# A graph network with two sweeps over the adjacency matrix: slots and adds of the first sweep placed by a list of its work, and the last diagonal block multiplied by halves of its rows

### What is the reference?

```python
# layer 0
d_inv_sqrt = rsqrt(sum(adj, axis=1) + 1e-6)
support = x @ weight
x = layernorm(x + d_inv_sqrt[:, None] * (adj + eye) * d_inv_sqrt[None, :] @ support)
# layer 1
agg = adj @ x
msg = relu(agg @ W_msg.T + b_msg)
x = layernorm(x + gru_cell(msg, x, W_ih, W_hh, b_ih, b_hh))
```

### What was edited?

The old rule that gives each unit its slot is replaced by a list: the program that builds the kernel steps through the work of SyncE, TensorE and VectorE, always taking next what is ready to begin first by a table of durations (in units of one load), and from that fixes each load's slot, the place of each transfer of `xt`, and the sum after which VectorE adds each group (`add_after`). The last eight units may take any of the 15 slots; before they took slots 4 to 11. Afterwards the slots are renamed, so that those freed first are the ones that the second sweep needs first. The order of the units and of the products is unchanged. The last burst of four products is done by halves of its rows: half 1 of all four units, half 0 of two, the turn of block 15, half 0 of the other two; VectorE adds each half by itself, and the turns, `hi` tiles and normalizations of blocks 15 and 14 are put in another order. The groups' banks are counted so that the last group has banks 2 and 3.

```diff
--- before.py
+++ after.py
@@ -74,36 +74,113 @@
 
 
 
-    free = {s: 0.0 for s in range(15)}
-    held, count = {}, {s: 0 for s in range(15)}
-    slot_of1, before1, loads1 = [], [], []
-    come, pe_at = 0.0, 0.0
-    left_at = {}
+    LANDS, REUSE = 0.93, 0.6
+    SUM, SUM_LOW, SUM_FIRST, FOLD, ADD = 0.92, 1.0, 0.8, 0.5, 0.52
+    PRODUCT, SELF, DEGREES, SUPPORT, FEATURE, EVICT, MARGIN = 1.38, 0.72, 0.68, 0.72, 1.9, 0.56, 0.8
+    stage_first, stage_of = {}, []
     for P in range(NP):
-        for t in stage_units(P):
+        stage_first[P] = len(stage_of)
+        stage_of += [P] * len(stage_units(P))
+    xt_after = {stage_first[P] + len(stage_units(P)) // 2: P + 1 for P in range(NP - 1)}
+    xt_after[2] = 0
+    own_first = {P: min(n for n in range(NT1) if stage_of[n] == P and T1[n][0] == P) for P in range(NP)}
+    pe_work = [("support", 0)]
+    for P in range(NP):
+        pe_work += [("product", t) for t in before_degrees[P]] + [("degrees", P)]
+        pe_work += [("product", t) for t in after_degrees[P]] + [("features", P)]
+        pe_work += [("support", P + 1)] * (P + 1 < NP) + [("product", t) for t in burst[P]]
+    landed, summed, multiplied, left, folded, featured, xt_there, supported = {}, {}, {}, {}, {}, {}, {}, {}
+    holder, slot_of1, before1, add_after, ended_groups = {}, [], [], {}, {}
+    now = {"sp": 0.8, "pe": 0.0, "dve": 0.0}
+    at_pe, at_sum, xt_next, to_fold = 0, 0, None, None
+    while at_pe < len(pe_work) or at_sum < NT1:
+        ready = []
+        if xt_next is not None:
+            if xt_next == 0 or xt_next - 1 in supported:
+                ready.append((max(now["sp"], supported.get(xt_next - 1, 0) + REUSE), 3, "xt", xt_next))
+        elif len(slot_of1) < NT1:
+            frees = []
+            for s in range(15):
+                m = holder.get(s)
+                if m is None:
+                    frees.append((0.0, s))
+                elif m in summed and (T1[m] in multiplied or not early_unit(*T1[m])):
+                    frees.append((max(summed[m], multiplied.get(T1[m], 0)) + REUSE, s))
+            if frees:
+                t, s = min(frees)
+                ready.append((max(now["sp"], t), 3, "load", s))
+        if at_pe < len(pe_work):
+            kind, of = pe_work[at_pe]
+            if kind == "product":
+                g = group_of[of]
+                needs = [landed.get(at1[of])] + [left.get(g - 2)] * (g >= 2 and groups[g][1][0] == of)
+            else:
+                needs = [{"support": xt_there, "degrees": folded, "features": featured}[kind].get(of)]
+            if None not in needs:
+                ready.append((max([now["pe"]] + needs), 2, kind, of))
+        if to_fold is not None:
+            ready.append((now["dve"], -1, "fold", to_fold))
+        elif at_sum in landed:
+            ready.append((max(now["dve"], landed[at_sum]), 1, "sum", at_sum))
+        ready += [(max(now["dve"], t), 0, "add", g) for g, t in ended_groups.items()]
+        begin, _, kind, of = min(ready)
+        at_pe += kind in ("product", "degrees", "features", "support")
+        if kind == "load":
             n = len(slot_of1)
-            slots = range(4, 12) if n >= NT1 - 8 else range(15)
-            s = min(slots, key=lambda s: free[s])
-            slot_of1.append(s)
-            before1.append(held.get(s))
-            count[s] += 1
-            loads1.append(count[s])
-            held[s] = n
-            come = max(come + 1, free[s] + 2.5)
-            if t in stage_products(P):
-                pe_at = max(pe_at, come + (8 if t in after_degrees[P] and t[0] == P else 0)) + 1.4
-                free[s] = pe_at
-                left_at[group_of[t]] = pe_at
-            else:
-                free[s] = 1e9 if kept_unit(*t) else come + 1
-        pe_at = max(pe_at, come + 3)
-        for t in burst[P]:
-            pe_at += 1.4
-            free[slot_of1[at1[t]]] = pe_at
-            left_at[group_of[t]] = pe_at
-    add_after = {g: min(NT1 - 1, max(int(left_at[g]) + 3, max(at1[t] for t in groups[g][1]))) for g in range(NP, len(groups))}
+            slot_of1.append(of)
+            before1.append(holder.get(of))
+            holder[of] = n
+            now["sp"] = begin + 1
+            landed[n] = now["sp"] + LANDS
+            xt_next = xt_after.get(n)
+        elif kind == "xt":
+            now["sp"] = begin + 0.5
+            xt_there[of] = now["sp"] + LANDS
+            xt_next = None
+        elif kind == "product":
+            now["pe"] = multiplied[of] = begin + PRODUCT + (SELF if of[1] == 4 * of[0] else 0)
+            g = group_of[of]
+            if groups[g][1][-1] == of:
+                if g < NP:
+                    left[g] = now["pe"] + EVICT
+                else:
+                    ended_groups[g] = now["pe"] + MARGIN
+        elif kind == "degrees":
+            now["pe"] = begin + DEGREES
+            featured[of] = now["pe"] + FEATURE
+        elif kind == "features":
+            now["pe"] = begin
+        elif kind == "support":
+            now["pe"] = supported[of] = begin + SUPPORT
+        elif kind == "sum":
+            P = stage_of[of]
+            now["dve"] = begin + (SUM_FIRST if of == own_first[P] else SUM if T1[of][0] == P else
+                                  SUM / 2 if T1[of][1] == 0 else SUM_LOW)
+            summed[of] = now["dve"]
+            at_sum += 1
+            if row_ends[T1[of][0]] == of:
+                to_fold = T1[of][0]
+        elif kind == "fold":
+            now["dve"] = folded[of] = begin + FOLD
+            to_fold = None
+        else:
+            now["dve"] = left[of] = begin + ADD
+            add_after[of] = at_sum - 1
+            del ended_groups[of]
+    freed_at = {s: max(summed[m], multiplied.get(T1[m], 0)) for s, m in holder.items()}
+    first_needed = [0, 12, 1, 13, 2, 14, 11, 3, 10, 9, 8, 7, 6, 5, 4]
+    place = dict(zip(sorted(freed_at, key=lambda s: freed_at[s]), first_needed))
+    slot_of1 = [place[s] for s in slot_of1]
+    held = {place[s]: n for s, n in holder.items()}
+    count, loads1 = {s: 0 for s in range(15)}, []
+    for s in slot_of1:
+        count[s] += 1
@@ -241,6 +318,10 @@
         def unit(s):
             return slot(s).rearrange("p (u r) -> p u r", u=2)
 
+        def group_bank(g, h):
+            return bank[(g + len(groups)) % 2 * 2 + h]
         def low(n):
 
             s = slot_of2[n]
@@ -300,16 +382,13 @@
                 if early_unit(*T1[m]):
                     sp.wait_ge(prod_done, product_no[T1[m]])
 
-            xt_at = {at1[stage_units(P)[8]]: P + 1 for P in range(NP - 1)}
             for n, (P, j) in enumerate(T1):
                 if before1[n] is not None:
                     slot_free1(before1[n])
                 s = slot_of1[n]
                 sp.dma_start(unit(s), adj_blocks[P * NP + (P - j // 4) % NP, j % 4]).then_inc(slot_in[s], 16)
-                if n == 2:
-                    load_xt(0)
-                if n in xt_at:
-                    load_xt(xt_at[n])
+                if n in xt_after:
+                    load_xt(xt_after[n])
 
             for n, (i, k) in enumerate(T2):
                 s = slot_of2[n]
@@ -369,6 +448,20 @@
             pe.wait_ge(zeroed, 3)
             pe.wait_ge(weights_in, NW * 16)
             support(0)
+            def half_product(P, j, h):
+                n, g = at1[(P, j)], group_of[(P, j)]
+                if h == 1:
+                    pe.wait_ge(slot_in[slot_of1[n]], loads1[n] * 16)
+                for u in range(2):
+                    mm = pe.matmul(group_bank(g, h)[:, :], feat0[:, j * 2 + u, :],
+                                   unit(slot_of1[n])[:, u, h * W:(h + 1) * W], start=False,
+                                   stop=j == 4 * P + 3 and u == 1, skip_group_check=True)
+                if h == 0:
+                    mm.then_inc(prod_done, 1)
+                elif j == 4 * P + 3:
+                    mm.then_inc(half_done, 1)
             for P in range(NP):
                 for R, j in before_degrees[P]:
                     product(R, j)
@@ -378,8 +471,14 @@
                 pe.wait_ge(feat0_ready, P + 1)
                 if P + 1 < NP:
                     support(P + 1)
-                for R, j in burst[P]:
-                    product(R, j)
+                    for R, j in burst[P]:
+                        product(R, j)
+            last = NP - 1
+            add_self(last, group_of[(last, 4 * last)], False)
+            for R, j in burst[last]:
+                half_product(R, j, 1)
+            for R, j in burst[last][:2]:
+                half_product(R, j, 0)
 
             def layer(n, stationary, acc, start, stop):
                 for c in range(KC):
@@ -425,7 +524,7 @@
             def turn(i):
                 q = norm_no[i]
                 if i in whole:
-                    group_left(pe, len(groups) - 1)
+                    pe.wait_ge(last_added, q + 1)
                 else:
                     pe.wait_ge(tall_ready, rows2.index(i) + 1)
```

(89 more changed lines are left out.)

### What does the profiler show before the change?

One profiled execution on the slowest core, in us unless ns is written; L12 is line 12 of the kernel. 1 busy time (PEld: TensorE's weight loads), 2 busy tenths in 40 slices (PEclk: granted clock), 3 DMA queues, 4 the chain that ended last, 5 costly groups with the idle time before them and its releaser, 6 DMA issues.

```text
span 1879.6 us, 16726 instructions
## 1 busy us (share of the span) xinstructions
PE 1704.1 (91%) x6416; PEld 1166.7 (62%) x6416; DVE 1445.6 (77%) x1348; ACT 644.8 (34%) x564; POOL 115.8 (6%) x110
## 2 busy tenths in 40 slices
PE   0088799997989988999999999999999999999995
PEld 0043344443444445888888888888777777777773
DVE  7978899999999945776666656555778787888884
ACT  0000000000000012444444444444566565656561
POOL 0000000000000010200000000000001101010111
PEclk8589999999999999999999999999999999999997
DMA  9989999999999851666566666656899898989880
GB/s 392 422 359 422 421 421 422 421 421 421 421 416 422 334 206 63 204 197 202 193 204 191 199 192 198 198 189 197 320 339 309 289 319 291 310 292 309 301 287 17
DMA packets 180927, 551.10 MB, mean 293 GB/s; under 512 B 13424, under 2 KB 13936, under 8 KB 148080
## 3 DMA queue, kind: packets, MB, share of 16 engines
q1 hardware_dynamic: 177280, 541.11, 77.9%
q0 software_dynamic: 2560, 8.39, 1.3%
q10 hardware_dynamic: 1008, 0.53, 0.1%
HBM read 545.79 MB, written 4.19 MB: 293 GB/s over the span
## 4 chain that ended last, share of the span: by engine, by line
PE 63%; DVE 21%; DMA 11%; issue 4%; ACT 1%; SPq 0%; POOL 0%; DVEq 0%; ACTq 0%; POOLq 0%
PE bank L388 16%; PE bank L389 16%; PE bank L390 16%; DVE colsum L657 10%; DMA kept<-adj_blocks 7%; PE bank L356 6%; DMA ring<-adj_blocks 4%; DVE feat L661 4%; DVE feat L664 3%; DVE part L637 1%; PE bank L455 1%; PE bank L459 1%; PE bank L460 1%; PE bank L468 1%; PE bank L466 1%
## 5 line engine op out<-in xcount | busy, mean ns | idle before, releaser
L682 DVE TENSOR_TENSOR lo<-ring,hi 128x2048 fp32r<-128x2048 f32 x208 | 474.8, 2288 | 301.0 <-ACT f L550 225.3
L544 ACT ACTIVATE hi<-ring 128x2048 fp32r<-128x2048 f32 x208 | 398.8, 1918 | 398.6 <-DMA ring<-adj_blocks 255.9
L388 PE MATMUL bank<-hi,x1s 128*128 128x512 f32 x1024 | 416.8, 407 | 6.4 <-DVE x1s L732 4.1
L390 PE MATMUL bank<-hi,x1s 128*128 128x512 f32 x1024 | 399.5, 390 | 0.0
L356 PE MATMUL bank<-kept,feat 128*128 128x512 f32 x736 | 335.0, 607 | 33.9 <-DMA kept<-adj_blocks 23.6
L389 PE MATMUL bank<-lo,x1s 128*128 128x512 f32 x832 | 324.8, 390 | 0.0
L356 PEld LDWEIGHTS bank<-kept,feat 128*128 128x128 f32 x736 | 140.2, 194 | 218.3 <-issue 167.3
L657 DVE TENSOR_TENSOR colsum<-colsum,kept 128x2048 f32<-128x2048 f32 x103 | 236.0, 2291 | 32.2 <-DMA kept<-adj_blocks 30.4
L388 PEld LDWEIGHTS bank<-hi,x1s 128*128 128x128 f32 x1024 | 192.7, 188 | 56.6 <-DVE lo L682 6.7
L390 PEld LDWEIGHTS bank<-hi,x1s 128*128 128x128 f32 x1024 | 192.6, 188 | 41.5
L517 ACT ACTIVATE dege<-bank 128x8 f32<-128x8 f32 x8 | 1.4, 177 | 523.9 <-PE bank L341 523.9
(11 more groups left out here) (96 smaller groups left out, 1540.3 us busy)
## 6 DMA issues: line engine op xcount, KB each, us to landing
ring<-adj_blocks SPq DMA_DIRECT2D x416, 512.0 KB, 5.2
kept<-adj_blocks SPq DMA_DIRECT2D x160, 1024.0 KB, 15.0
pool<-adj_blocks SPq DMA_DIRECT2D x49, 1024.0 KB, 16.7
more<-adj_blocks SPq DMA_DIRECT2D x96, 512.0 KB, 6.1
ring<-adj_blocks SPq DMA_DIRECT2D x47, 1024.0 KB, 15.2
xt<-x_t SPq DMA_DIRECT2D x8, 512.0 KB, 6.6
xin<-x POOLq DMA_DIRECT2D x16, 256.0 KB, 3.3
out<-y POOLq DMA_DIRECT2D x16, 256.0 KB, 4.0
```

The lines of the kernel that those rows point to most:

```text
L388: pe.matmul(acc[:, :], fh, ah, start=start and c == 0, stop=False, skip_group_check=True)
L390: mm = pe.matmul(acc[:, :], fl, ah, start=False, stop=stop and c == KC - 1, skip_group_check=True)
L544: ins = act.activation(hi[:, n % NHI], raw(slot_of2[n]), ACT.Copy)
L682: ins = dve.tensor_tensor(flat(low(n)), flat(raw(slot_of2[n])), flat(hi[:, n % NHI]).bitcast(f32), ALU.subtract)
```

### How long did it take before?

| what | value |
| --- | --- |
| median of three runs | 1881.12 us |
| the profiled execution's own time | 1881.41 us |
| its span | 1879.6 us |
| TensorE matmul (PE) busy | 1704.1 us, 91% |
| VectorE (DVE) busy | 1445.6 us, 77% |
| ScalarE (ACT) busy | 644.8 us, 34% |
| moved by DMA | 551.10 MB, mean 293 GB/s |

### Did it help?

The kernel now needs 0.94% less time.

| kernel | median, us | lowest to highest, us | runs |
| --- | --- | --- | --- |
| before | 1880.65 | 1879.24 to 1881.31 | 4 |
| changed | 1862.72 | 1862.23 to 1863.63 | 4 |

The changed kernel takes 0.9906 of the time, 95% interval 0.9889 to 0.9923: 17.9 us less. Its profiled execution took 1862.33 us, with a span of 1860.5 us against 1879.6 us. TensorE is busy 1700.9 us and VectorE 1446.5 us, as before within 4 us: what went is waiting.

The account below looks back on a forecast made before the run. First sweep held by transfers to 100 us, transfers and VectorE from 120 to 644 us, TensorE at its end. Terms 4 + 8.4 + 3 + 5 = 20.4 us off 1881.1 us: 1861 us, range 1850 to 1872.

Parts of the forecast that it names:

- The step that the last eight units no longer wait for eight particular slots: End of first sweep: last load issued near 655 us, not 681.5 us, so the product of 691.3 us gains 8.4 us.
- The step of the adds: Product of 650.1 us: waited 2.2 us for an add, then ran 2 us slow; 3 us of 4.2 us taken.
- The step of the slots in the dip: Transfers between 100 and 120 us: better slot order saves most of 6.5 us lost; 4 us carried to the end.
- The step of the last diagonal block by halves of its rows: Before second-layer matmuls: 4.1 us idle and 2 us slow matmuls go, a tile wait may return 1 us; 5 us taken.
- The step that the gain reaches the end: From 760 us on: TensorE always busy with unchanged work, so the 20.4 us gain should reach the end.
- The way to a slower kernel: SyncE's fixed load order: a late-freed slot stops later loads; four more 6.5 us dips give near 1887 us; slower, chance 0.04.
- the first and third terms: First: slots in the dip at 100 to 120 us, 4 us; third: adds at the product of 650.1 us, 3 us.

### Why the prediction of 1861 us was right, and which of its steps were mis-sized

The forecast was 1861 us, 1850 to 1872, and the time is 1862.72 us against 1880.65 us. The main cause of the gain is that TensorE no longer waits at the end of the first sweep, where it has a backlog and sets the time. In the kernel before, its product at 650.1 us waited 2.2 us and its product at 691.3 us 6.4 us, each for an add by VectorE that freed a PSUM bank (TensorE's accumulator), and each then ran 2 us slow. With only two adds moved up and the last eight loads let into any slot, the kernel before takes 1868.19 us, 12.6 us of the 17.9 us. The last block's halves with their new order are worth another 4.9 us, and everything else that the list places 0.6 us, less than the executions of one kernel differ.

- The step that the last eight units no longer wait for eight particular slots, 8.4 us. The size held (the last load is issued at 649.5 us and not at 681.5 us), but the cause was told too simply. Two things held that product, one over the other: late loads made the last sums late, and the add that it needed stood behind those sums in VectorE's fixed order. Free slots alone gave 6.3 us. The two adds alone gave 7.3 us: the product then began 11.1 us earlier, at 680.2 us, but the matmuls of the degrees behind it waited 3.7 us for the late sums. Together they gave 12.6 us. In the traces, from the start of TensorE's backlog near 560 us to the last block, the slots save 8.4 us, the adds 5.5 us and both 12.6 us, not 13.9 us. Either removes the wait of 6.4 us, and only both remove what comes next.
- The step of the adds, of whose 4.2 us the forecast took 3 us. This term was mis-sized: the whole 4.2 us came, 2.2 us of wait and 2.0 us of slow matmuls (both edits together save 12.6 us in the traces, the slots alone 8.4 us). TensorE has no other wait there that could take a part of it back.
- The step of the slots in the dip, by which most of the 6.5 us that transfers lose between 100 and 120 us are saved and 4 us reach the end. This term was mis-sized too, and it is the step that failed. Half of that was recovered and the sums ran 4.5 us earlier at 121 us, but only 1.9 us arrived at TensorE's backlog at 560 us, and 0.2 us in a second trace of the same first sweep. VectorE, busy 98 of the 100 us from 300 to 400 us in both kernels, lost the lead in two waits of 1.55 us and 2.01 us (469.8 and 554.7 us) for products whose adds the list had put too early in its order. The forecast counted the new places of the adds as a gain alone. With the old places for all adds but the two that matter, VectorE kept its 3.9 us, TensorE began its backlog 4.0 us earlier, and the kernel took 1858.46 us, 4.3 us less than the change. Putting just two of the early adds one sum later gave nothing (1862.82 us), as the same waits turned up at the next adds.
- The step of the last diagonal block by halves of its rows, so that normalization runs beside products, 5 us. Right in size: with the block multiplied whole and the old order of the turns and tiles, the changed kernel takes 1867.63 us, 4.9 us more. The 4.13 us idle before the first second-layer matmul are gone. Of them 0.98 us come back, not in a wait for a tile, as forecast, but in one for the normalized rows of block 14. The halves without the new order were not run.
- The step that the gain reaches the end, as TensorE is always busy from 760 us on. Right: 18.7 us at the first second-layer matmul, 19.1 us at the end of the span.
- The way to a slower kernel (the listed order is wrong and stops all loads) is not seen. Apart from the dip at 100 to 120 us, which is half as deep, transfers run at 414 to 422 GB/s in each slice of the page from 140 to 651 us. The list did err, but with the adds, not with the slots.

The terms add up to 1.9 + 8.4 + 4.2 + 4.7 = 19.2 us in the profiled pair, by the times of the same work in both traces. The product at 671.0 us in the kernel before begins 6.0 us earlier, which are the 1.9 us and the 4.2 us; the last block's first product begins 14.4 us earlier, 8.4 us more; the end of the span is 19.1 us earlier, 4.7 us more. The errors of the first and third terms were opposite in sign, so that 20.4 us was so close is in part luck. The list by itself (all slots, xt transfers and adds) brings nothing that can be measured over the two small edits: what its slots win early its adds lose again. With the old adds its slots and transfers would be worth some 5 us, an estimate from the runs: 1867.63 us less 4.3 us is 1863.3 us, against 1868.19 us. That is near the 4 us which the forecast carried.

The products behind the two late waits took 5.4 us each, where 32 matmuls back to back take 13.9 us, 3.4 us for a product, and this doubled the price of the short wait at 650 us. The granted clock was 0.83 from 650 to 660 us before and 1.00 after. Not every short wait did this. In the kernel before, eight waits of 1.2 to 1.4 us from 189 to 224 us, one before each product, left the products at 3.7 us and the granted clock at 1.00. One of them:

```profile
204.02 3.70 PE L356 MATMUL bank<-pool,feat 128*128 128x512 f32 x8 [1.27 <-DMA pool<-adj_blocks]
```

The Trainium skill (TensorE: Matmul & The Clock Gate, What's actually happening) calls the slow clock the default, and says that activity releases it. The traces agree: behind idle times of 2.2 and 6.4 us each of the first four matmuls of a product is followed by the next one after 0.78 to 1.01 us, and the last ones after 0.43 us.

That VectorE could not win the lead back is seen in its rows: a sum takes 2.29 us in every kernel. The Trainium skill (VectorE: DVE Perf Modes, Why `tensor_tensor` can't do 2×_2P or 4×) has a tensor_tensor without the double rate, because its second operand takes the read port that would be needed for it. The traces agree: VectorE copies 128x2048 f32 in 1.23 us and adds two of that size in 2.29 us. No run here tried another form of the sum.

### What carries over to other kernels?

Where an engine works through a fixed order, look for waits that lie one over the other: what the first one hides is paid when it goes, so price both edits alone and together (up to the start of the last block 8.4 us and 5.5 us alone, 12.6 us together). A piece of work that frees a buffer can stand too early in a busy engine's order as well as too late; too early cost the busy engine its lead here (two waits, 3.6 us), and 3.5 us of short waits of the freed engine before its backlog began cost less than that lead was worth. Follow a lead through the trace by the start of the same numbered piece of work in both kernels: it shows where it is won, and where it is lost. Two traces of the same work differed by up to 1.6 us at such a point here, so a small lead needs more than one pair.

### What did the runs show of the hardware?

Idle time ahead of TensorE was paid for more than once. In the kernel before with two adds moved, 3.74 us of waiting for VectorE's last sums were followed by degrees of 3.57 us in place of 1.84 us, and by three products of 11.98 us in place of 10.55 us: 3.2 us more behind a wait of 3.7 us. A single wait of 2.2 us inside otherwise unbroken products was followed by 2.0 us of slow matmuls, while waits of 1.2 to 1.4 us, one before each of eight products, were followed by none.
